# Bias strips after the slot loads, bias products moved, and the output gate folded into the last weight, in a two-layer transformer kernel

### What is the reference?

```python
# layer 0, feed forward: rows scattered to expert slots, two products, gathered back
buf = zeros((E, C, D)).at[chosen_e, pos_c].add(x_flat * kept)
h   = gelu(einsum('ecd,edf->ecf', buf, w1) + b1)
eo  = einsum('ecf,efd->ecd', h, w2) + b2
y   = eo[chosen_e, pos_c] * (chosen_p * kept)

# layer 1, attention: the bias depends on memory minus context position only
weights = softmax(scores + rel_emb[rp_bucket].transpose(2, 0, 1))

# layer 1, feed forward: the part that the change touches at the end
out = 0
for e in range(E):
    gate  = count_e * val_sum                 # val_sum = sum of the two best scores
    inter = x @ wi.T + bi + (x @ lora_A[e].T) @ lora_B[e].T
    out   = out + gate * (relu(inter) @ wo.T + bo)
x = x + gb * out                              # gb: one vector of 128 for each batch
```

### What was edited?

The loads of the two bias strips are issued behind the eight loads of the expert slots, not ahead of the wait for the scatter. The first two bias products stand ahead of the turning of batch two's rows, not between the logits and the ranks, with sixteen idle products behind them (fourteen ahead before), and the idle blocks between the turnings grow from 2 and 3 to 5 and 6. GpSimd multiplies `wo` and `bo` by the gate of each batch once; `y_rows` uses the gated weight, takes the hidden chunks in the outer loop with a wait for each chunk, and writes half of the last group to a second bank. VectorE adds the gated bias to `x` ahead of the product and needs one pass over PSUM behind it.

```diff
 # SyncE
             sp.wait_ge(ev("vec_stored"), 16)
+            sp.wait_ge(ev("scattered"), 16 * NT)
+            for e in range(E):
+                sp.dma_start(slot_rows[...e...], slots_in[...e...]).then_inc(ev("slots_loaded%d" % e), 16)
             sp.wait_ge(ev("pv0"), NT)
             sp.wait_ge(ev("scores0"), NT)
             load_strips(sp, 0)
             load_strips(sp, 1)
-            sp.wait_ge(ev("scattered"), 16 * NT)
-            for e in range(E):
-                sp.dma_start(slot_rows[...e...], slots_in[...e...]).then_inc(ev("slots_loaded%d" % e), 16)
 # GpSimd, behind split_rows(1)
+            def gate_weights():
+                for b in range(B):
+                    g = mod[:, 1, b, 3, :]
+                    link(pool.tensor_tensor(bo_gated[:, b, :], bob, g, ALU.mult))
+                    pool.tensor_tensor(bo_gated[:, b, :], bo_gated[:, b, :], bo_gated[:, b, :], ALU.add)
+                    pool.tensor_tensor(wo_gated[:, b, :, :], wT[:, WO:WO + FC, :], bc_tiles(g, FC), ALU.mult).then_inc(ev("wo_gated"), 1)
 # ScalarE
-            norm_out(1, (1,))
 ...
-            exp_logits0(0)
             vec_out(0)
             vec_out(1)
+            norm_out(1, (1,))
+            exp_logits0(0)
             exp_logits0(1)
 # VectorE
-            def y_out(k):
-                dve.wait_ge(ev("y_full"), k + 1)
-                dve.scalar_tensor_tensor(out=h[:, 4 * k:4 * k + 4, :], in0=bc_tiles(bob, 4), scalar=2.0,
-                                         in1=CX[...], op0=ALU.mult, op1=ALU.add).then_inc(ev("y_out"), 1)
+            def x_biased(k):
+                dve.wait_ge(ev("wo_gated"), k // 2 + 1)
+                for t in range(4 * k, 4 * k + 4):
+                    ins = dve.scalar_tensor_tensor(out=x[:, t, :], in0=bo_gated[:, k // 2, :], scalar=st[:, 7, t:t + 1],
+                                                   in1=x[:, t, :], op0=ALU.mult, op1=ALU.add)
+                link(ins)
             def y_added(k):
-                (four passes h = h * gate * gb, then one add to x)
+                dve.wait_ge(ev("y_full"), k + 1)
+                for t in range(4):
+                    at = 4 * k + t
+                    ins = dve.scalar_tensor_tensor(out=x[:, at, :], in0=y_bank(k, t), scalar=st[:, 7, at:at + 1],
+                                                   in1=x[:, at, :], op0=ALU.mult, op1=ALU.add)
+                ins.then_inc(ev("y_ready"), 1)
 # TensorE, layer 0
-            keep_clock(PT[0], 14)
-            turn_rows(1, 2)
-            keep_clock(PT[0], 2)
-            turn_rows(1, 3)
-            keep_clock(PT[0], 3)
-            logits0(1)
             pe.wait_ge(ev("ld_rel"), 32)
             bias_columns(0)
             bias_columns(1)
+            keep_clock(four_sc[3], 16)
+            pe.wait_ge(ev("vec_ready"), 2)
+            turn_rows(1, 2)
+            keep_clock(four_sc[3], 5)
+            turn_rows(1, 3)
+            keep_clock(four_sc[3], 6)
+            logits0(1)
             ranks0(1)
 # TensorE, layer 1
             def y_rows(k):
-                pe.wait_ge(ev("hidden_sum"), FC * (k + 1))
+                pe.wait_ge(ev("wo_gated"), k // 2 + 1)
                 if k >= 1:
-                    pe.wait_ge(ev("y_out"), k)
-                for t in range(4):
-                    for c in range(FC):
-                        ins = mm(CX[:, t * P:(t + 1) * P], act_r[...], wT[:, WO + c, :], ...)
+                    pe.wait_ge(ev("y_ready"), k)
+                if k == 3:
+                    pe.wait_ge(ev("low_split"), 4)
+                for c in range(FC):
+                    pe.wait_ge(ev("hidden_sum"), FC * k + c + 1)
+                    for t in range(4):
+                        ins = mm(y_bank(k, t), act_r[...], wo_gated[:, k // 2, c, :], ...)
                 ins.then_inc(ev("y_full"), 1)
```

More of the change, by code:

```diff
@@ L160, in build @@
         bob = part(flat, 26 * P, D)
+        wo_gated = woall[:, :, :].rearrange("p (b c) d -> p b c d", b=B)
+        bo_gated = part(flat, 28 * P, B * D).rearrange("p (b d) -> p b d", b=B)
         gbb = part(flat, 27 * P, E)
@@ L206, in build, with y_bank @@
         WI, LA, WO, LB = 0, 4, 5, 9
+        def y_bank(k, t):
+            return (MI if k == 3 and t >= 2 else CX)[:, t * P:(t + 1) * P]
         def bc_rows(ap, n):
@@ L289, in rows_bank @@
         def rows_bank(n, k):
-            if n >= 2 and k >= 2:
-                return (CX if (n == 2) == (k == 2) else MI)[:, :]
+            if n == 3 and k >= 2:
+                return (MI[:, :], PT[1])[k - 2]
+            if n == 2 and k >= 2:
+                return (CX, MI)[k - 2][:, :]
             if n == 0:
@@ L641, in _ @@
             sp.wait_ge(ev("vec_stored"), 16)
+            sp.wait_ge(ev("scattered"), 16 * NT)
+            for e in range(E):
+                sp.dma_start(slot_rows[:, e * CT:(e + 1) * CT, :],
+                             slots_in[e * CAP:(e + 1) * CAP, :].rearrange("(t p) d -> p t d", p=P)).then_inc(ev("slots_loaded%d" % e), 16)
             sp.wait_ge(ev("pv0"), NT)
@@ L645, in _ @@
             load_strips(sp, 1)
-            sp.wait_ge(ev("scattered"), 16 * NT)
-            for e in range(E):
-                sp.dma_start(slot_rows[:, e * CT:(e + 1) * CT, :],
-                             slots_in[e * CAP:(e + 1) * CAP, :].rearrange("(t p) d -> p t d", p=P)).then_inc(ev("slots_loaded%d" % e), 16)
             for e in range(E):
@@ L803, in _ @@
                     split_rows(1)
+                    gate_weights()
             for k in range(2, 4):
@@ L1301, in hidden_sums, with y_added @@
                     tt(act_r[:, 0, c, :], act_r[:, 0, c, :], act_r[:, 1, c, :], ALU.add).then_inc(ev("hidden_sum"), 1)
-            def y_out(k):
-                dve.wait_ge(ev("y_full"), k + 1)
-                dve.scalar_tensor_tensor(out=h[:, 4 * k:4 * k + 4, :], in0=bc_tiles(bob, 4), scalar=2.0,
[L1307 to L1313, removed]
+            def x_biased(k):
[4 more added lines that the diff above has]
+                link(ins)
+            def y_added(k):
+                dve.wait_ge(ev("y_full"), k + 1)
                 for t in range(4):
[L1315 to L1318, removed]
+                    at = 4 * k + t
+                    ins = dve.scalar_tensor_tensor(out=x[:, at, :], in0=y_bank(k, t), scalar=st[:, 7, at:at + 1],
+                                                   in1=x[:, at, :], op0=ALU.mult, op1=ALU.add)
+                ins.then_inc(ev("y_ready"), 1)
             for n in range(TILES + 4):
@@ L1346, in _ @@
             low_masked(1)
-            y_out(0)
             inverse_roots(tiles(1))
             rows_out(tiles(1))
+            x_biased(0)
+            y_added(0)
             hidden_sums(1)
             router_shift(3, tiles(1), router_logits(MI, TB))
-            y_added(0)
             router_probs(3, tiles(1))
@@ L1355, in _ @@
             spread(2)
-            y_out(1)
             low_masked(2)
             spread(3)
+            x_biased(1)
             y_added(1)
+            x_biased(2)
             hidden_sums(2)
             low_masked(3)
-            y_out(2)
+            x_biased(3)
             y_added(2)
             hidden_sums(3)
-            y_out(3)
             y_added(3)
@@ L1549, in _ @@
                     ranks0(0)
-            keep_clock(PT[0], 14)
-            turn_rows(1, 2)
-            keep_clock(PT[0], 2)
-            turn_rows(1, 3)
-            keep_clock(PT[0], 3)
-            logits0(1)
-            pe.wait_ge(ev("ld_rel"), 32)
             def bias_columns(k):
                 mm(vec_banks[k][0:H, :], rel_sb, hot_sb[:, k * 512:(k + 1) * 512], start=True, stop=True).then_inc(ev("vec_full"), 1)
+            pe.wait_ge(ev("ld_rel"), 32)
             bias_columns(0)
             bias_columns(1)
+            keep_clock(four_sc[3], 16)
[5 more added lines that the diff above has]
+            logits0(1)
             ranks0(1)
@@ L1689, in y_rows @@
             def y_rows(k):
-                pe.wait_ge(ev("hidden_sum"), FC * (k + 1))
+                pe.wait_ge(ev("wo_gated"), k // 2 + 1)
                 if k >= 1:
-                    pe.wait_ge(ev("y_out"), k)
-                for t in range(4):
-                    for c in range(FC):
-                        ins = mm(CX[:, t * P:(t + 1) * P], act_r[:, 0, c, t * P:(t + 1) * P], wT[:, WO + c, :],
-                                 start=(c == 0), stop=(c == FC - 1))
+                    pe.wait_ge(ev("y_ready"), k)
[4 more added lines that the diff above has]
+                    for t in range(4):
+                        ins = mm(y_bank(k, t), act_r[:, 0, c, t * P:(t + 1) * P], wo_gated[:, k // 2, c, :],
+                                 start=(c == 0 and (t == 0 or (k == 3 and t == 2))), stop=(c == FC - 1),
+                                 skip_group_check=True)
                 ins.then_inc(ev("y_full"), 1)
@@ L1720, in _ @@
             turn_rows(3, 2)
-            pe.wait_ge(ev("y_out"), 1)
+            pe.wait_ge(ev("masked"), 4)
```

### What does the profiler show before the change?

One profiled execution on the slowest core, in us unless ns is written; L12 is line 12 of the kernel. 1 busy time (PEld: TensorE's weight loads), 2 busy tenths in 40 slices (PEclk: granted clock), 3 DMA queues, 4 the chain that ended last, 5 costly groups with the idle time before them and its releaser, 6 DMA issues. The chain is left out here.

```text
span 966.7 us, 25357 instructions
## 1 busy us (share of the span) xinstructions
PE 907.8 (94%) x10193; PEld 665.8 (69%) x10193; DVE 590.6 (61%) x1355; ACT 642.1 (66%) x1094; POOL 292.3 (30%) x367
## 2 busy tenths in 40 slices
PE   8998897469999999999999999999999999998987
PEld 5685675247776777767677777767676777776776
DVE  5556011675665666666666666666666666677975
ACT  3451242267878878787888787778778787884442
POOL 4233801503324142323314232332423223215110
PEclk9997799589999999999999999999999999999999
DMA  8400711100020002002000200200020010000000
GB/s 244 146 2 22 255 30 51 38 1 2 2 92 2 2 2 92 2 2 92 1 3 1 92 2 2 92 2 2 2 92 1 3 35 8 3 1 2 1 23 22
DMA packets 27128, 35.48 MB, mean 37 GB/s; under 512 B 6042, under 2 KB 21716, under 8 KB 26836
## 3 DMA queue, kind: packets, MB, share of 16 engines
q1 hardware_dynamic: 25988, 31.76, 10.1%
q0 software_dynamic: 1024, 2.10, 0.7%
HBM read 28.48 MB, written 5.37 MB: 35 GB/s over the span
## 5 line engine op out<-in xcount | busy, mean ns | idle before, releaser
L554 DVE CUSTOM_DVE_ANT_0 soft<-SC,strips 128x1024 f32<-128x1024 f32 x256 | 303.3, 1222 | 78.5 <-PE SC L396 78.5
L515 ACT ACTIVATE soft<-soft,nmax 128x1024 f32<-128x1024 f32 x256 | 294.1, 1150 | 2.7 <-DVE nmax L554 2.6
L432 PE MATMUL CX<-PTs,V 128*64 128x256 f32 x2048 | 244.7, 381 | 0.0
L500 ACT COPY PTs<-PT 128x1024 f32<-128x1024 f32 x128 | 129.6, 1012 | 138.1 <-PE PT L415 138.1
L396 PE MATMUL SC<-qk 64*128 64x512 f32 x1536 | 211.9, 408 | 6.6 <-DVE nmax L554 6.4
L415 PEld LDWEIGHTS PT<-ident,soft 64*128 64x128 f32 x4096 | 158.8, 139 | 69.8 <-issue 28.2
L432 PEld LDWEIGHTS CX<-PTs,V 128*64 128x64 f32 x2048 | 142.5, 137 | 92.8 <-issue 35.0
L562 DVE COPY PTs<-PT 128x512 f32<-128x512 f32 x128 | 88.5, 691 | 160.8 <-PE PT L415 160.7
L415 PE MATMUL PT<-ident,soft 64*128 64x64 f32 x4096 | 176.1, 226 | 3.7 <-ACT PTs L507 2.4
L396 PEld LDWEIGHTS SC<-qk 64*128 64x128 f32 x1536 | 137.4, 188 | 32.0 <-issue 4.6
L343 POOL CAST qk<-raw_qk 128x512 fp32r<-128x512 f32 x60 | 36.8, 614 | 259.2 <-ACT raw_qk L319 259.2
(11 more groups left out here) (269 smaller groups left out, 992.3 us busy)
## 6 DMA issues: line engine op xcount, KB each, us to landing
strips<-bias_vec SPq DMA_DIRECT2D x8, 1920.0 KB, 7.0
arena<-in_L_ffn_w SPq DMA_DIRECT2D x1, 2048.0 KB, 12.2
slots_in<-arena SPq DMA_DIRECT2D x1, 1536.0 KB, 8.7
arena<-slots_in SPq DMA_DIRECT2D x8, 192.0 KB, 4.4
slots_out<-arena SPq DMA_DIRECT2D x8, 192.0 KB, 2.0
x<-in_L_attn_x SPq DMA_DIRECT2D x2, 512.0 KB, 4.4
out<-x SPq DMA_DIRECT2D x4, 256.0 KB, 2.3
arena<-in_L_wmod SPq DMA_DIRECT2D x2, 384.0 KB, 5.6
```

Source lines behind the costliest of these rows:

```text
L432: ins = pe.matmul(CX[hd * DK:(hd + 1) * DK, 0:2 * P], V1[:, vb, t, hd * DK:(hd + 1) * DK], PTs[:, g % 2, hd, t, :], start=(t == 0), stop=( ...
L500: act.copy(turned_out(n, 0), turned_in(0)).then_inc(ev("ptA_out"), 1)
L515: act.activation(soft[:, n % RING, hd, :], soft[:, n % RING, hd, :], ACT.Exp, bias=nmax[:, j:j + 1], scale=-1.0, accum_out=rsum[:, hd, n % ...
L554: dve.tensor_tensor_reduce(soft[:, n % RING, hd, :], SC[hd][:, :], strips[:, u // B % 2, hd, i * P:i * P + S], 1.0, 3.4e38, ALU.add, ALU.m ...
```

### How fast was the old version?

| what | value |
|---|---|
| time, median of 3 (range) | 961.58 us (961.52 to 962.05) |
| the profiled execution, its own time | 968.43 us |
| its span | 966.7 us |
| TensorE matmul busy | 907.8 us, 94% |
| ScalarE / VectorE / GpSimd busy | 66% / 61% / 30% |
| granted TensorE clock, mean | 0.969 |
| first slot turned for the experts | 114.78 us |
| last expert product ends | 161.9 us |
| last output store issued | 963.95 us |

### What happened to the run time?

The kernel now needs 1.0% less time.

| | before | after |
|---|---|---|
| median of 4 executions | 961.74 us (961.52 to 962.05) | 952.46 us (951.46 to 954.47) |
| ratio after to before, 95% interval | | 0.9895 (0.9879 to 0.9910) |
| profiled execution, its own time / its span | 968.43 / 966.7 us | 954.47 / 952.7 us |
| mean granted clock | 0.969 | 0.975 |
| first slot turned | 114.78 us | 107.23 us |

The change made the kernel 9.3 us faster (8.7 to 11.6 us by the interval). The two traces differ by more, 14.0 us, because the profiled execution of before was itself 6.7 us longer than the timed median; how much of that its trace shows is told with the experiments. So a difference between these two traces is put down to the change only where a second trace of the same code has it too.

A forecast was written before the change was run, and what follows sets the result against it. The prediction took two serial stretches as bounding, ahead of the experts and at the end, with 690 us of attention only shifting. About 6.3 us in front and 6.2 us at the end made 12.5 us: 949.0 us, within 945.0 to 954.0 us.

The forecast's parts named there:

- The strips swell the gaps behind the scatter; moving them gives 3.7 us: Between last scatter and first rows at TensorE: gaps of 4.4 and 3.8 us fall to about 2 and 2.5 us.
- The bias products and the clock give 2.6 us up to the slot numbers: Logits to ranks: removing bias products brings ranks some 1.1 us forward; a higher clock shrinks logits and ranks by 1.7 us.
- Chunks, one pass behind the product and the earlier router give 6.2 us at the end: Feed-forward end: 3.3 us behind the last hidden sum, later groups about 3 us forward; about 6.2 us in all.
- The new work on GpSimd falls in its idle time: GpSimd's added work was taken to fall where it is idle; no cost was put into the sum.
- The clock may stay at half through the experts: Slower case, chance 0.03: TensorE idles before earlier slots, expert products at half clock cost 25 us, ending at 974 us.

### Why the prediction held, and why its gain was a third too high

The kernel became 9.3 us faster (ratio 0.9895, interval 0.9879 to 0.9910), to 952.46 us; the forecast was 12.5 us, to 949.0 us within 945.0 to 954.0 us. The main cause is the order of the loads: with the two 1920 KB strip loads behind the slot loads, and nothing else changed, the kernel took 955.97 us against 962.15 us, that is 6.2 us, and its trace reached attention 5.6 us earlier. The second is the end of the feed-forward part: with it changed alone the kernel took 958.78 us against 962.15 us, 3.4 us less. With the bias products moved alone nothing certain was gained (962.11 us). Traces lined up at the first batch's slot numbers show 6.9 us up to attention and 3.9 us at the end for the whole change; with 0.7 us more in attention itself, which the change leaves alone, that is 10.1 us, inside the 8.7 to 11.6 us of the timed runs.

- *The strips swell the gaps behind the scatter; moving them gives 3.7 us.* Right, and low: in the whole change 4.4 us from the last scatter's issue to the first slot load became 1.3 us, and 3.8 us from there to the first turned slot became 2.5 us, 4.5 us in all. Moved alone, the strips gave 5.6 us up to attention, since TensorE's idle time ahead of the first slot went too, and with it the low clock behind: first to third slot took 4.0 us instead of 5.3 us. The forecast had no term for that.
- *The bias products and the clock give 2.6 us up to the slot numbers.* Right at that point: 3.3 us earlier, the logits 1.85 us instead of 3.42 us. But the forecast carried this to the end unchanged. With these products moved alone, TensorE then waited 4.6 us for the first slot instead of 3.8 us, ran the first slots at a granted clock of 0.53, and had 1.1 us left at the start of attention; on top of the strips' move they brought 1.3 us in the traces. So the two terms ahead of the experts, 3.7 and 2.6 us, came out as 5.6 and 1.3 us: that their sum of 6.3 us lies near the 6.9 us measured is in part luck, two errors that cancel.
- *Chunks, one pass behind the product and the earlier router give 6.2 us at the end.* From the first product with `wo` to the end it was 7.0 us, more than forecast. Behind the fourth sum of the last group the gain was 3.3 us, as forecast; ahead of it 3.7 us, where the forecast had about 3 (with the 3.3 us that makes 6.3 us, not 6.2 us). With the old loop order of that product put back and the rest kept, that stretch gained 1.1 us only, 5.9 us less: the order of the loops is worth most of it. It takes away waits of 1.3 to 1.8 us ahead of the product and the low clock that followed one of them (5.44 us against 3.82 us for the same product). The new order of VectorE's steps, with the first group's last step ahead of the next group's sums and no longer within its routing, brought nothing that shows: with the old loop order the later groups' products started 0.1 us earlier to 0.4 us later than before.
- *The new work on GpSimd falls in its idle time.* **This is the step that failed.** It put the cost of multiplying the weights by the gate at nothing, because GpSimd was idle there. But its six multiplications and additions ran beside VectorE's small router steps, which make the first group's expert masks, and TensorE waits for these. Two of the steps took 1.17 and 1.24 us instead of 0.22 and 0.16 us, TensorE waited 3.2 us for the masks instead of 0.9 us and then ran at a granted clock of 0.57 for 2.8 us, and the first product with `wo` came 3.1 us later than it could. The same loss is there with the end changed alone, and it is gone with this work put later. So the end gave 3.9 us, 7.0 less 3.1, and not 6.2 us. Put later, the work slowed VectorE's four sums of the routed halves instead (4.90 us against 2.73 us), and only 0.9 us were won in the trace, none that the timed runs can tell (951.75 us against 952.46 us).
- *Folding gate and bias into the weight* therefore does not seem to pay for itself here. With the old loop order and the fold, the stretch from the last of attention to the end took 74.3 us in the trace against 72.2 us before: the fold, with the new order of VectorE's steps, gains 1.1 us behind the first product and costs 3.1 us ahead of it. That the chunk order would gain as much without the fold is not shown: it was not run.
- *The clock may stay at half through the experts.* It did not: its mean was 0.70 from the first to the third slot, and it was 1.00 behind that.

The two profiled executions differ by 14.0 us, 4.7 us more than the timed ones. A second trace of the same front reached attention 5.1 us earlier than the trace of before, which had a stall of about 3 us ahead of ScalarE's copy of V that no operand explains. What the other 2 us are stays open.

### What carries over to other kernels?

Issue bulk loads that are needed late behind the small loads on the path, even where there is bandwidth on average: here 3.8 MB needed over 75 us later held back 1.5 MB that was needed at once. Where an engine waits for several partial results, take them in the order in which they come: the wait goes, and with it, in one of the places here, a low TensorE clock behind it. Before moving work to an idle GpSimd, look at what VectorE does in that stretch, and whether the trace already has such VectorE steps beside GpSimd work and without it (here 1.06 and 0.23 us): idle is not free if VectorE's short steps are what the others wait for.

### What was not expected of the hardware?

- A small VectorE step can last as long as the GpSimd instruction beside it: 128x8 elements took 1.24 us beside a GpSimd multiplication of 1.26 us, and 0.16 us without it. It works the other way too: with the gating beside the hidden sums, GpSimd's second multiplication grew from 1.29 to 1.72 us (at 893.11 and 896.04 us with this work put later).
- A wait of TensorE as short as 1.4 us ahead of the first slots, whose products leave gaps themselves, went with a lower clock: with it the granted clock averaged 0.70 over the first to third slot, without it 1.00, at a cost of 1.7 us. A wait of 1.6 us between long products, ahead of the last product with `wo`, did not: the clock stayed at 1.00.
